# Context, gate weights and second-half values move into jobs 0 to 3, and a term's rows lie six partitions apart

## The diff under test

The context load is issued after the self-attention stores and the first maxima instead of before them, the gate weights at step (1, 0), and the second half's constant rows and the second half of x earlier. Second-half values and the context transposes (`v` 1, `kx` 0 and 1) leave the list ahead of job 0 and become side work of steps (0, 1), (1, 0) and (1, 1); what follows from the context moves to later steps. A term's 16 rows are `i, i + 6, i + 12, ...` in both queries and keys instead of `16 i` to `16 i + 15`. The up weights are loaded at step (4, 3) instead of (3, 1).

```diff
+    def term_rows(i):
+        return slice(i, SPARE, TERMS)
...
-    FIRST = [("mt", 0), ("kx", 0), ("v", 1), ("kx", 1), ("mt", 1)]
+    FIRST = [("mt", 0), ("mt", 1)]
...
+        "v": [None, (0, 1)],
+        "kx": [(1, 0), (1, 1)],
...
-    LOAD_STEP = {(3, 1): 1, (6, 3): 2}
+    LOAD_STEP = {(1, 0): 0, (4, 3): 1, (6, 3): 2}
+    CROSS_MID, CROSS_LOW, SEND_KX = (2, 0), (2, 1), (3, 0)
...
-                to = slice(HD * i, HD * i + HD)
+                to = term_rows(i)
...
             load_x(0)
+            load_x(1)
             load_w(Wq, wq, s_w[0])
             load_w(Wk, wk, s_w[1])
-            load_x(1)
             load_rows(0)
             load_w(Wv, wv, s_w[2])
-            sp.dma_start(ctx_in[:, :, :], ctx.rearrange("(c p) d -> p c d", p=128)).then_inc(s_ctx, 16)
-            load_ffn(0)
+            load_rows(1)
             for item, part in (("q", 0), 0), (("k", 0), 0), (("k", 0), 1), (("q", 1), 0), (("q", 1), 1), (("q", 1), 2), (("k", 1), 0):
                 send_part(sp, item, part)
             send_maxima(0)
             for part in (1, 2):
                 send_part(sp, ("k", 1), part)
+            sp.dma_start(ctx_in[:, :, :], ctx.rearrange("(c p) d -> p c d", p=128)).then_inc(s_ctx, 16)
             send_maxima(1)
-            load_rows(1)
...
-                if step == (2, 0):
+                if step == SEND_KX:
                     for m in range(KC):
                         send_parts(sp, ("kx", m))
...
             max_parts(0)
             max_parts(1)
-            for m in range(KC):
-                cross_rest(m)
...
-                if (j, kt) == (1, 0):
+                if (j, kt) == CROSS_MID:
+                    for m in range(KC):
+                        cross_rest(m)
+                if (j, kt) == CROSS_LOW:
                     for m in range(KC):
                         cross_low(m)
...
-                if (j, kt) == (0, 1):
+                if (j, kt) == CROSS_MID:
                     for m in range(KC):
                         cross_mid(m)
```

More of the change, by code:

```diff
@@ L146, in decoder_kernel @@
         for n, step in enumerate(at):
-            BESIDE[step].append((kind, n))
+            if step:
+                BESIDE[step].append((kind, n))
     AFTER = [("ot", NJ - 1), ("x2", 1), ("gu", 5), ("ln3", 1), ("dn", 0), ("yt", 1), ("dn", 1)]
@@ L234, in decoder_kernel @@
         s_ffn = [sem(f"ffn_in{i}") for i in range(3)]
-        s_lq_rows, s_lk_rows = [sem(f"lq_rows{b}") for b in range(2)], [sem(f"lk_rows{u}") for u in "sx"]
+        s_lq_rows, s_lk_rows = [sem(f"lq_rows{b}") for b in range(2)], [[sem(f"lk_rows_s{b}") for b in range(2)], sem("lk_rows_x")]
         s_out = sem("out")
@@ L339, in load_rows @@
                 sp.dma_start(LQ[SPARE:128, :, cols], lq_rows[:, :, cols]).then_inc(s_lq_rows[b], 16)
-                sp.dma_start(LK[S][SPARE:128, :, cols], lk_self_rows[:, :, cols]).then_inc(s_lk_rows[S], 16)
+                sp.dma_start(LK[S][SPARE:128, :, cols], lk_self_rows[:, :, cols]).then_inc(s_lk_rows[S][b], 16)
             def load_ffn(i):
                 w = FFN[i][1]
-                if i:
+                if i == 1:
                     sp.wait_ge(s_kx_lo, KC)
@@ L662, in max_product @@
                         pe.wait_ge(s_lq_rows[b], 16)
-                        pe.wait_ge(s_lk_rows[S], 16 * (b + 1))
+                        pe.wait_ge(s_lk_rows[S][b], 16)
                     elif b == 0:
```

## The program it belongs to

```python
def attn(x, Wq, Wk, Wv, Wo):            # causal, ALiBi
    q, k, v = (heads(x @ W.T) for W in (Wq, Wk, Wv))
    scores = einsum('bhqd,bhkd->bhqk', q, k) * hd ** -0.5 - slopes * (pos_q - pos_k)
    scores = where(causal, scores, -inf)
    return merge(softmax(scores) @ v) @ Wo.T

def cross(query, ctx):                  # no weights: keys and values are the context
    return merge(softmax(q_heads @ ctx_heads.T * hd ** -0.5) @ ctx_heads)

x = x + attn(layernorm(x), Wq, Wk, Wv, Wo)
x = x + cross(layernorm(x), ctx)
h = layernorm(x)
x = x + (silu(h @ wg.T) * (h @ wu.T)) @ wd.T    # weights are integers / 127
```

## Baseline

| | |
|---|---|
| time before, median of 3 | 199.56 us |
| the profiled execution: its own time, span | 201.49 us, 197.6 us |
| spans of the 8 cores | 180.0 to 197.6 us |
| busy share of the span: TensorE, VectorE, ScalarE, GpSimd | 85%, 58%, 52%, 23% |
| share of the chain that ended last: TensorE, DMA, ScalarE | 57%, 17%, 8% |
| TensorE busy in 10 to 20, 20 to 30, 30 to 35 us | 9.62, 1.15, 4.63 us |
| TensorE busy in 50 to 60, 60 to 80, 80 to 100 us | 10.00, 19.32, 17.19 us |

### Profiler output for the unedited kernel

The page is one execution under the profiler, slowest core; times in us unless marked ns, Lnnn a source line. Parts: engine busy times, 40 slices in busy tenths (PEclk is TensorE's granted clock), DMA queues, the critical chain, the costliest instruction groups (busy, mean ns, idle before and its releaser), DMA issues.

```text
span 197.6 us, 3434 instructions; the slowest of 8 cores (180.0 to 197.6 us)
## 1 busy us (share of the span) xinstructions
PE 168.1 (85%) x1217; PEld 96.4 (49%) x1217; DVE 114.1 (58%) x315; ACT 102.4 (52%) x209; POOL 45.7 (23%) x91
## 2 busy tenths in 40 slices
PE   6899209984998999949999998599999999985982
PEld 6678106742453555404445453134333548445982
DVE  1384008493787569426887667266898553426471
ACT  2132000654349849832847576268775585842260
POOL 1267000325000063340220602000110031403071
PEclk9998755887688888865888888768888888898797
DMA  5899993538039961970000019100000000000101
GB/s 139 199 298 144 147 195 75 78 83 189 5 76 121 123 166 27 120 175 1 1 3 1 0 31 124 9 2 2 3 2 0 4 0 1 3 0 13 40 3 60
DMA packets 17027, 13.17 MB, mean 67 GB/s; under 512 B 1104, under 2 KB 16336, under 8 KB 16976
## 3 DMA queue, kind: packets, MB, share of 16 engines
q1 hardware_dynamic: 16816, 12.39, 35.8%
q0 software_dynamic: 192, 0.52, 1.8%
HBM read 6.03 MB, written 0.52 MB: 33 GB/s over the span
## 4 chain that ended last, share of the span: by engine, by line
PE 57%; DMA 17%; ACT 8%; SPq 6%; DVE 4%; issue 3%; POOL 2%; POOLq 0%; DVEq 0%; ACTq 0%
PE max_ps L671 15%; PE pv_ps L696 14%; PE score_ps L680 11%; DMA lk_self<-parts_k 7%; DMA lq<-parts_q 6%; SPq L302 4%; PE side L588 3%; DMA lk_self<-lk_self_dram 3%; PE side L511 2%; PE side L554 2%; ACT probs L866 2%; POOL hid_lo L437 2%; PE side L572 2%; PE side L563 1%; DMA rows<-x_dram 1%
## 5 line engine op out<-in xcount | busy, mean ns | idle before, releaser
L866 ACT ACTIVATE probs<-score_ps 128x512 f32<-128x512 f32 x104 | 56.7, 593 | 29.7 <-PE score_ps L680 14.7
L919 DVE TENSOR_REDUCE mx<-max_ps 128x1 f32<-128x512 f32 x64 | 42.1, 686 | 19.2 <-PE max_ps L671 18.6
L927 DVE CUSTOM_DVE_ANT_0 max_scratch<-max_ps,max_mask 128x128 bf16<-128x128 f32 (+3 forms) x64 | 28.4, 487 | 23.6 <-PE max_ps L671 20.0
L671 PE MATMUL max_ps<-lk_cross,lq 128*128 128x512 bf16 x64 | 27.0, 461 | 5.5 <-DMA lq<-parts_q 5.5
L671 PE MATMUL max_ps<-lk_self,lq 128*128 128x128 bf16 (+3 forms) x64 | 17.5, 364 | 12.7 <-DMA lk_self<-parts_k 8.8
L696 PE MATMUL pv_ps<-probs,v_cross 128*32 128x256 f32 x256 | 23.7, 448 | 0.4 <-ACT probs L866 0.4
L680 PE MATMUL score_ps<-lq,lk_cross 128*128 128x256 bf16 x128 | 23.3, 311 | 0.3 <-ACT probs L866 0.2
L410 POOL CAST mxp<-mx 128x8 bf16<-128x8 f32 x16 | 3.0, 190 | 80.7 <-DVE mx L927 45.8
L680 PE MATMUL score_ps<-lq,lk_self 128*128 128x256 bf16 (+1 forms) x96 | 18.9, 291 | 0.5 <-ACT probs L866 0.5
L787 ACT ACTIVATE mT<-side 8x256 bf16<-8x256 bf16 x16 | 6.0, 372 | 23.5 <-PE side L563 23.5
L696 PE MATMUL pv_ps<-probs,v_self 128*32 128x256 f32 (+1 forms) x192 | 16.6, 425 | 0.0
(11 more groups left out here) (135 smaller groups left out, 258.2 us busy)
## 6 DMA issues: line engine op xcount, KB each, us to landing
lq<-parts_q SPq DMA_DIRECT2D x21, 128.0 KB, 5.6
lk_cross<-w_stage SPq DMA_DIRECT2D x12, 128.0 KB, 5.9
lk_self<-parts_k SPq DMA_DIRECT2D x11, 128.0 KB, 4.7
w_stage<-w_gate_dram SPq DMA_DIRECT2D x1, 768.0 KB, 14.6
w_stage<-w_up_dram SPq DMA_DIRECT2D x1, 768.0 KB, 10.2
w_stage<-w_down_dram SPq DMA_DIRECT2D x1, 768.0 KB, 5.7
rows<-x_dram SPq DMA_DIRECT2D x2, 256.0 KB, 4.5
lq<-lq_rows_dram SPq DMA_DIRECT2D x2, 256.0 KB, 6.7
```

Of the source, the lines that this page charges most:

```text
L671: last = nc.tensor.matmul(max_ps[at][:, keys * c:keys * c + keys], LQ[:, GH * g + h, 128 * r:128 * r + 128], LK[u][:, GH * g + h, 0:keys], ...
L866: nc.scalar.activation(P[n % P_RING][:, heads[0]:heads[-1] + 1, 0:wd], score_ps[e % RING][:, 0:len(heads) * wd].rearrange("p (h c) -> p h ...
L919: nc.vector.tensor_reduce(mx[j % MAX_AHEAD][:, r - HT * b, heads[0]:heads[0] + 1], ps[:, 0:keys], AX.X, ALU.max).then_inc(s_max, 1)
L927: last = nc.vector.tensor_tensor_reduce(max_scratch[n % 2][:, of], ps[:, of], max_mask[:, T - keys:T], 1.0, -3e38, ALU.add, ALU.max, mx[j ...
```

## A guess before measuring

Two DMA waits, not an engine, were taken to bound the kernel's start. Gains of 11 us, less 3.5 and 1.5, plus 1, made about 7 us: 192.5 us predicted, between 187 and 198.5.

## Timing with the edit

Faster: a run takes 7.2% less time than it did.

The kernel took 187.02 us in the median of 10 runs (183.96 to 187.57), against 199.54 us for the kernel before in the median of 10 runs (197.58 to 202.02). It is faster by 12.5 us between these medians, where 7 us had been forecast. The ratio of the two, which is taken over the fast runs alone, is 0.9278, with a 95% interval of 0.9178 to 0.9377; of 199.54 us that makes 185.1 us, a gain of 14.4 us.

A forecast was written before the change was run, and what follows sets the result against it.

The forecast's parts named there:

- the 2.93 us wait for the constant rows: TensorE's idle time for the second half's constant rows near the start; forecast to go, gaining 2.9 us.
- a term that the sum had put at 1 us: At the two waits for the second queries: quicker stores may take a microsecond off.
- The five microseconds in front: At the kernel's start: the first maximum product comes some 5 us earlier, with loads moved and stores spread over more partitions.
- The forecast's way to the other side: Late context holds TensorE in job 1, constant rows keep first stores late: about 204 us; slower given 0.07.
- Three microseconds from a shorter list ahead of job 0: Ahead of job 0: context transposes, values (2.12 us) and following copies leave the chain, saving about 3 us.
- The price of the values beside the steps: Between attention steps, TensorE nearly always busy: values cost 2.12 us, part of 3.5 us returned with two transpose sets.
- The 1 to 2 us forecast for a transpose that waits for the late context: On TensorE: a transpose waiting for the later context costs 1 to 2 us more, 1.5 in the sum.

## Afterwards

### Why the prediction was wrong

**Direction and place.** The forecast was faster, 192.5 us, with a range from 187 to 198.5 us. The 187.02 us measured lie at its very edge, and by the ratio of 0.9278 the time is 185.1 us, below it. That DMA waits bounded the start was right, as was that the first maximum product would come about 5 us earlier (6.6 us here) and that the 2.93 us wait for the constant rows would go. But the gain was 12.5 us in the medians, not 7, and most of it came from a term that the sum had put at 1 us.

**The main cause is the row layout, and the step that failed is its worth at the second queries.** That step said that quicker stores may take a microsecond off the two waits for the second queries; by the starts of the same products in both traces it was 9 us (the kernel after is ahead by 6.87 us at job 7 and by 15.97 us at job 12). The change was said to spread each store over more partitions; it writes 16 partitions either way, and only moves them apart. With nothing changed but the row layout the kernel fell from 199.81 to 188.44 us, 11.4 us; with everything changed but the layout it took 196.79 us. A store to 16 neighbouring partitions was finished every 1.18 us while one was issued every 0.65 us, so a queue grew behind each set of six: the last one landed after 6.3 us. With the rows apart it landed after 2.5 us, and the two waits of 2.68 and 2.83 us for the second queries were gone, not shortened. The sign was to be seen in the kernel before: two sets of six equal stores, the second with no other load behind it, and landing times that grew from 3.7 to 6.3 us and from 3.8 to 6.0 us.

**The second cost of a wait was left out.** With the old layout put back in cross-attention alone the kernel took 193.80 us, 6.8 us more than the kernel after, for 5.2 us of idle TensorE. In the kernel before, after one such wait of 2.68 us, the granted clock was 0.50, the lower of its two levels, between 88 and 90 us, and 0.66 in the mean of ten fully busy microseconds, against 0.81 in the same stretch after. The page "TensorE: Matmul & The Clock Gate" of the Trainium skill, in its part on the clock gate, describes activity that releases a throttle which idleness brings back; the trace agrees, with products of 619 ns behind the wait and of 437 ns where there was none.

**The five microseconds in front came mostly from the layout.** The step named the loads taken out of the queue and the spread stores together and did not divide the 5 us between them. The layout alone brought the first maximum product from 29.61 to 24.84 us, 4.8 us; the moves alone to 28.04 us, 1.6 us. The moves also put 512 KB of constant rows ahead of the first stores, and these took the freed place: with the new layout and those rows late again the first maximum product came at 20.46 us instead of 22.97 us, with no store waited for, though the time changed by 1.3 us only. The forecast's way to the other side, that the constant rows keep the first stores late, was right in part; that the late context would hold TensorE was not.

**Three microseconds from a shorter list ahead of job 0 did not exist, and the gap cost clock.** The step said that the values, the context transposes and the copies leave the chain and so save about 3 us there. From job 0's to job 1's transposed maxima (small products on TensorE, once in every job) it was 4.08 us before, with all that work between them, and 3.91 us after with none: VectorE and GpSimd were not ready with job 1's maxima, and TensorE stood idle for 3.25 us instead. In the kernel before these maxima were ready at 37.21 us and their transposes started at 38.36 us, so the list had held them up by 1.15 us at most. The idleness had a price besides. From job 1's to job 2's transposed maxima the kernel before took 4.67 us at a granted clock of 0.81 and the kernel after 6.39 us, nearly all of it busy, at 0.52. Two rows of windows, before and after:

```profile
38.36:43.03 4.67, 4.17 (x43) 2.58 (x44) 3.18 (x25) 2.77 (x6) 1.55 (x3) 0.81 0.55 83
```

```profile
30.55:36.94 6.39, 6.21 (x42) 3.70 (x42) 3.85 (x28) 2.17 (x4) 0.39 (x2) 0.52 0.93 226
```

So this step had the wrong sign: the kernel after is ahead by 7.64 us at job 0 and by 6.09 us at job 2, so that 1.5 us were lost. With the values alone put back there the kernel took 182.94 us, 4.1 us under the kernel after (2.6 us between cores of the same clock), and the same stretch ran at a clock of 1.00 instead of 0.54 on a core of the faster kind. No run changed the clock and nothing else. The price of the values beside the steps was sized well: 2.39 us after, in a stretch where TensorE was busy throughout, for the 2.12 us in the sum. They lie where the wait for the constant rows was, so that the end of that wait of 2.93 us moved the kernel after only from 6.09 us ahead at job 2 to 7.04 us ahead at job 3.

**The rest.** The 1 to 2 us forecast for a transpose that waits for the late context are in no row of TensorE's waits after. A small wait that was not forecast is ScalarE's for the up weights, which are now loaded later: a landing of 5.18 us is on the chain, with 0.65 us of idle ScalarE ahead of their conversion.

The largest part is shown by runs that change the layout alone. Summed in one order, before to moves (2.75 us, from 199.54 and 196.79), then the layout in self-attention (2.99 us), then the layout in cross-attention (6.78 us), the steps make the 12.5 us; the runs were made on several chips, where the kernel before took 199.54 to 199.93 us.

### What to carry to other kernels

When a row of equal small stores lands later and later, divide the growth by their number: if a store takes longer to finish than to issue, look at which partitions it writes before moving other loads out of its way. Spreading 16 rows two apart instead of side by side cost one line and gave as much as spreading them six apart. Before work is moved out of a busy-looking list, ask what its engine would do in that place instead: work that fills a wait for another engine's result is free where it stands. Where the engine is TensorE, read the granted clock of the stretch behind the gap as well: here a gap of 3.25 us made the next stretch 1.7 us longer.

### What the runs showed of the hardware

- A 128 KB store from 128 partitions to 16 neighbouring ones was finished every 1.18 us in a row of six (landing 3.7 to 6.3 us), and with rows two or six apart the row showed no growth at all (2.5 to 2.6 us and 2.3 to 2.5 us).
- The 16,816 packets of the main queue, with the same bytes, took 70.7 us of 16 engines' time in the kernel before and 51.3 us after. With the moves alone the share was 38.6% of 192.8 us, 74.4 us, and with the layout alone 28.8% of 182.3 us, 52.5 us; it is the layout that makes the packets cheaper.
- Other transfers gain too: the 768 KB of up weights landed 10.2 us after their issue in the kernel before, with twelve slow stores ahead of them, and after 5.2 us with the layout alone.
- Behind idleness of TensorE of 2 to 3 us its granted clock was at or near the lower level: 0.50 between 88 and 90 us behind a wait of 2.68 us in the kernel before, 0.52 over 6.39 us behind one of 3.25 us after, and 0.54 over 6.20 us behind one of 2.16 us on another core, where it was 1.00 with the gap filled by values.
